# A macaron block on one core: the causal mask moves from TensorE products to selects on GpSimd behind the exponential, and the mixing is issued in seven pieces

## The chip, the core and the metric

One core of a Trainium2 chip runs the whole program. The metric is device microseconds (us) of one execution, the median of several. Engines are named as in the profile: PE is TensorE (PEld its weight loads), DVE is VectorE, ACT is ScalarE, POOL is GpSimd, SP is SyncE, which here only issues DMAs (SPq is its queue).

## The reference, cut to what matters

The block is a feed-forward layer with experts, an attention layer and a second feed-forward layer. Only the attention changes. It has 4 batches of 1024 tokens and 16 heads; three attentions over the same queries are mixed with gates. Two of them, with latent keys and with window keys, are causal; the third, over 64 chosen tokens, is not.

```python
def _attn(q, k, v, causal):
    scale = 1.0 / math.sqrt(q.shape[-1])
    s = jnp.einsum('bhqd,bhkd->bhqk', q, k) * scale
    if causal:
        mask = jnp.tril(jnp.ones((Tq, Tk), dtype=bool))
        s = jnp.where(mask, s, jnp.finfo(s.dtype).min)
    return jnp.einsum('bhqk,bhkd->bhqd', jax.nn.softmax(s, axis=-1), v)
...
out = g[:, 0] * a1 + g[:, 1] * a2 + g[:, 2] * a3
out = out.transpose(0, 2, 1, 3).reshape(B, T, N_HEAD * V_HEAD)
return out @ w_proj
```

## The kernel before

The attention works through 16 groups, each of one batch and four heads (HG = 4, j = 0 to 3). `group_plan()` writes one order of steps for a group, and each engine walks this one list, picking the steps that are its own. The list has, for each head, the scores `("S", j, k, p, c)`, with k the kind of keys (0 latent, 1 window, 2 chosen), p the tile of 128 keys (0 to 7) and c the half of 512 queries; the products with the values `("PV", j, p)`; and at its end `("OUT", j)`, in which DVE copies the sum of the head out of psO (line 1793). Between these stand fillers: maxima of the next head (`MAX`, `MERGE`, `MAXROW`), projections of the next group (`G`), their rotations (`ROPE` and `JOIN` on POOL, with a conversion on ACT at line 1852 between the two), the output products (`G out`), and `INVERT` and `MIX`. A filler is given a place on a scale on which each head has length 1: `INVERT` at 0.45, `MIX` at 0.9, both in head 0.

Scores are computed with the keys on the partitions. PE forms a tile in three products (lines 2006 to 2008); where the tile touches the diagonal, a fourth product (line 2010, `mask`) adds a large negative number to the entries of later keys. ACT takes the exponential out of the PSUM ring `psS` of two banks into one of three buffers `prob` (line 1914). `values(j, p)` (line 2030) multiplies the buffer by V into `psO`. Which PV follows which tile of scores is set by `PV_AFTER`. Tile p writes the buffer that tile p - 3 used, so its exponential waits for that PV.

```python
PV_AFTER = {2: (0, 1), 4: (2, 3), 6: (4, 5), 7: (6, 7)}
PROBS = 3
```

`MIX` belongs to the group before. When its four heads are done, SP stores the sums of the softmax to memory, loads them again in one small tile, DVE inverts them and multiplies the gates (`INVERT`, lines 1748 and 1749), SP stores the result to `s_inverses` (line 1534) and loads it in three DMAs of 512 KB, spread over partitions, into `o_inv` (line 1539; the source is `s["inverses"][..].unsqueeze(1).broadcast_to([HG, DV, T])`). `mix_group` on POOL (lines 1457 to 1469) waits until all three have landed (`inverse_in`), and then runs three multiplications, two additions and two steps that write the two fp16 halves of `mix`. SP waits for `mix_done` before it moves the outputs of the next heads into `o_val`, and PE before the output products, which stand in head 3. After the last group DVE runs `mix_group`, as POOL does for the others.

POOL also runs `copy_values(j)`, at the step `chosen_o` of head j, and `add_result` (line 1637), which issues the DMAs of the output; each waits in POOL's one queue, in the order of the list.

Of the kernel before, what the change touches and what calls it, by code (L numbers as in the profile page):

```python
# [25 lines left out]
P = 128  # L26
# [78 lines left out]
def constants():  # L105

    ident = np.eye(P, dtype=np.float32)
    upto = np.triu(np.ones((P, P), np.float32))
    inv = (1.0 / np.power(10000.0, np.arange(0, ROPE, 2) / ROPE)).astype(np.float32)
    angle = np.outer(np.arange(T, dtype=np.float32), inv)  # L110
    cos, sin = np.cos(angle), np.sin(angle)
    big = (32768.0 * ident).astype(np.float16)
    later = np.arange(P)[:, None] < np.arange(P)[None, :]
    hide = np.where(later, -65504.0, 0.0).astype(np.float16)
    return {
        "c_ident": ident,
        "c_upto": upto,
        "c_expert": np.tile(np.arange(E, dtype=np.float32), (P, GT)),
        "c_who": 1.0 + np.arange(N, dtype=np.float32).reshape(NT, P).T,
        "c_keep": np.tile(np.arange(KEEP, dtype=np.float32), (P, 1)),  # L120
        "c_cosT": np.tile(cos.T, (HG, 1)).astype(np.float32),
        "c_sinT": np.tile(sin.T, (HG, 1)).astype(np.float32),
        "c_cos": cos.astype(np.float32),
        "c_sin": sin.astype(np.float32),
        "c_shift": np.stack([np.stack([np.full((HG, T), SHIFT if r == k else 0.0, np.float16) for r in range(3)])
                             for k in range(3)]),
        "c_mask": np.concatenate([big, hide], axis=1),
        "c_hide": np.concatenate([np.zeros((P, BANK - P)), np.where(later, -3.0e38, 0.0)], axis=1).astype(np.float32),
    }
# [1027 lines left out]
PV_AFTER = {2: (0, 1), 4: (2, 3), 6: (4, 5), 7: (6, 7)}  # L1157
PROBS = 3

# [111 lines left out]
def group_plan():  # L1271

    queues = [spread(with_ropes(PROJECT, 1), *JOBS_SPAN), [(0.45, ("INVERT",)), (0.9, ("MIX",))], []]
# [63 lines left out]
def attention(nc, consts, s):  # L1337
# [7 lines left out]
    with ExitStack() as ctx:  # L1345
# [10 lines left out]
        ident, mask = sb("ident", [P, P]), sb("mask", [P, 2, P], F16)  # L1356
# [36 lines left out]
        m_seen, hidden = sem("m_seen"), sem("hidden")  # L1393
# [6 lines left out]
        CONSTS = 16 * (5 + 3)  # L1400
# [14 lines left out]
        row_jobs = [n + 1 for n, x in enumerate(jobs) if x[0] == "MAXROW"]  # L1415

# [39 lines left out]
        def mix_group(engine, n):  # L1456

            engine.wait_ge(inverse_in, n * 48 + 48)
            for k in range(3):
                engine.tensor_tensor(o_val[:, k, :], o_val[:, k, :], o_inv[:, k, :], ALU.mult).then_inc(weighed, 1)  # L1460
            engine.wait_ge(weighed, n * 5 + 3)
            engine.tensor_tensor(o_val[:, 0, :], o_val[:, 0, :], o_val[:, 1, :], ALU.add).then_inc(weighed, 1)
            engine.wait_ge(weighed, n * 5 + 4)
            engine.tensor_tensor(o_val[:, 0, :], o_val[:, 0, :], o_val[:, 2, :], ALU.add).then_inc(weighed, 1)

            engine.wait_ge(weighed, n * 5 + 5)
            engine.tensor_tensor(mix[:, 0, :], o_val[:, 0, :], zero[:, :].broadcast_to([P, T]), ALU.add).then_inc(mix_done, 1)
            engine.wait_ge(mix_done, n * 2 + 1)
            engine.tensor_tensor(mix[:, 1, :], o_val[:, 0, :], mix[:, 0, :], ALU.subtract).then_inc(mix_done, 1)
# [4 lines left out]
        def _(sp):  # L1474
            sp.dma_start(ident[:, :], consts["c_ident"]).then_inc(const_in, 16)
            sp.dma_start(mask[:, :, :], consts["c_mask"].rearrange("p (a q) -> p a q", a=2)).then_inc(const_in, 16)
# [122 lines left out]
        def _(pool):  # L1599
# [82 lines left out]
        def _(dve):  # L1682
# [125 lines left out]
            mix_group(dve, B * G)  # L1808
# [111 lines left out]
        def _(pe):  # L1920
# [78 lines left out]
            def scores(j, k, p, c, u):  # L1999
# [5 lines left out]
                diagonal = a == p * P  # L2005
# [52 lines left out]
            for batch_ in range(B):  # L2058
                for n in (batch_ * G + g for g in range(G)):
                    a = d = done = u = heads = 0  # L2060
                    for x in plan:
# [37 lines left out]
                        elif kind == "PV":  # L2099
# [6 lines left out]
                            pe.wait_ge(exp_done, n * NU + unit_of[(j, WINDOW_KEYS, p, HB - 1)] + 1)  # L2106
                            values(j, p).then_inc(pv_mm, 1)
# [58 lines left out]
```

## Time and profile before

| quantity | value |
|---|---|
| time before, median of 3 runs | 3383.77 us (3373.76 to 3385.34) |
| the profiled execution, its time | 3377.8 us |
| its span | 3376.0 us |
| instructions | 51794 |
| mean granted clock of TensorE | 0.923 of full speed |
| PE busy | 2897.0 us (86%) |
| DVE, ACT, POOL busy | 51%, 40%, 30% |

The attention is the part from about 720 to 2957 us; the feed-forward layers lie on both sides of it. Lines of the program are those of the kernel before. A group of the attention takes about 139 us. An engine that is busy 99% of a stretch sets its length, unless the work itself waits inside; an idle engine costs only where another waits for it.

### The profile page before, as it was taken

The page shows a single profiled execution, that of the slowest core. Times are in us where ns is not written, and L with a number is a line of the kernel's source. Part 1 is how long each engine was busy: PE and PEld are TensorE (multiplying, and loading weights), DVE is VectorE, ACT ScalarE, POOL GpSimd, SP SyncE. Part 2 cuts the span into 40 slices and gives each one's busy share as a digit, 9 for nine tenths or more (in the row PEclk, how much of TensorE's full clock was granted, in tenths as well). Part 3 has the DMA queues.
Part 4 walks back from the last instruction along what each step waited for, and adds up shares of the span by engine and source line. Part 5 has one row for each costly group of instructions (what it writes and reads, how often), then busy time and mean ns, then how long its engine had stood idle before and what let it go on. Part 6 is the DMA issues. An engine that isn't in the chain of part 4 may idle for free. (4 is left out here: it accounts for less than half of the span.)

```text
span 3376.0 us, 51794 instructions
## 1 busy us (share of the span) xinstructions
PE 2897.0 (86%) x19005; PEld 1538.6 (46%) x19005; DVE 1731.0 (51%) x4437; ACT 1341.8 (40%) x2799; POOL 1022.5 (30%) x775
## 2 busy tenths in 40 slices
PE   5499552489999999999999999999999999914898
PEld 4377432234444444444444444444444444413676
DVE  5555363245555555555554555555555555524643
ACT  2255230134444444444444444444444444401343
POOL 3622110321314223143231432314223142315522
PEclk9999775689999999999999999999999999955899
DMA  5553422323151441413415234141441514454541
GB/s 197 170 172 86 115 90 63 94 84 95 42 130 51 103 102 48 127 59 98 105 45 129 68 87 108 42 128 50 107 102 46 122 51 109 106 130 150 164 117 19
DMA packets 191436, 329.94 MB, mean 98 GB/s; under 512 B 50686, under 2 KB 138298, under 8 KB 184536
## 3 DMA queue, kind: packets, MB, share of 16 engines
q1 hardware_dynamic: 154220, 283.32, 28.3%
q0 software_dynamic: 34176, 41.96, 7.2%
q8 instruction: 149, 2.44, 0.3%
q10 hardware_dynamic: 2795, 1.45, 0.1%
q14 instruction: 96, 0.78, 0.1%
HBM read 166.04 MB, written 73.12 MB: 71 GB/s over the span
## 5 line engine op out<-in xcount | busy, mean ns | idle before, releaser
L1914 ACT ACTIVATE a_prob<-a_psS 128x512 f32<-128x512 f32 (+3 forms) x1536 | 734.1, 490 | 762.1 <-PE a_psS L2010 550.7
L1729 DVE CUSTOM_DVE_ANT_0 a_psM<-a_psM,a_hide 128x128 f32<-128x128 f32 (+3 forms) x1040 | 508.4, 499 | 338.3 <-PE a_psM L1995 335.2
L2030 PE MATMUL a_psO<-a_prob,a_V 128*33 128x512 f32 (+3 forms) x3072 | 575.1, 494 | 0.0
L1732 DVE TENSOR_REDUCE a_parts<-a_psM 128x1 f32<-128x512 f32 x520 | 357.4, 687 | 140.4 <-PE a_psM L1995 137.9
L1460 POOL TENSOR_TENSOR a_o_val<-a_o_val,a_o_inv 128x1024 f32<-128x1024 f32 x48 | 111.5, 2349 | 620.0 <-DMA a_o_inv<-s_inverses 620.0
L2006 PE MATMUL a_psS<-a_Q,a_KW 99*128 99x512 f16 (+3 forms) x768 | 256.7, 334 | 41.5 <-ACT a_prob L1914 37.1
L2006 PE MATMUL a_psS<-a_Q,a_K 99*128 99x512 f16 (+3 forms) x768 | 256.6, 334 | 11.9 <-DMA a_Q<-a_max_rows 9.9
L2007 PE MATMUL a_psS<-a_Q,a_KW 96*128 96x512 f16 (+3 forms) x768 | 254.7, 332 | 0.0
L2007 PE MATMUL a_psS<-a_Q,a_K 96*128 96x512 f16 (+3 forms) x768 | 253.7, 330 | 0.0
L2008 PE MATMUL a_psS<-a_Q,a_KW 96*128 96x512 f16 (+3 forms) x768 | 252.5, 329 | 0.0
L2008 PE MATMUL a_psS<-a_Q,a_K 96*128 96x512 f16 (+3 forms) x768 | 251.1, 327 | 0.0
L1995 PE MATMUL a_psM<-a_K,a_Q 96*128 96x512 f16 (+3 forms) x780 | 239.7, 334 | 12.8 <-DMA a_K<-s_kr 12.7
L2030 PEld LDWEIGHTS a_psO<-a_prob,a_V 128*33 128x33 f32 x3072 | 146.2, 110 | 227.8 <-issue 173.5
L1995 PE MATMUL a_psM<-a_KW,a_Q 96*128 96x512 f16 (+3 forms) x780 | 248.7, 336 | 0.7 <-DVE a_parts L1729 0.7
L2010 PE MATMUL a_psS<-a_mask 128*128 128x128 f16 x1024 | 225.8, 221 | 0.0
L1706 DVE SCALAR_TENSOR_TENSOR a_parts<-a_psG,a_cos 128x512 f32<-128x512 f32 (+1 forms) x162 | 96.8, 598 | 245.0 <-PE a_psG L1928 208.2
L1637 POOL DMA_DIRECT2D s_x<-a_o_inv x64 | 77.1, 1219 | 330.2 <-ACT a_o_inv L1817 281.6
L1793 DVE COPY a_o_raw<-a_psO 128x1024 f32<-128x1024 f32 x64 | 78.4, 1225 | 184.1 <-PE a_psO L2030 182.2
L1729 DVE DVE_READ_ACCUMULATOR2_ANT a_parts<- 128x1 f32 x1040 | 146.6, 141 | 0.1
L1928 PE MATMUL a_psG<-a_XB,a_W 128*128 128x512 f16 x582 | 141.9, 380 | 2.8 <-DVE a_Qs L1692 2.8
L2006 PEld LDWEIGHTS a_psS<-a_Q,a_KW 99*128 99x128 f16 x768 | 75.0, 98 | 141.1 <-ACT a_prob L1914 103.4
L1995 PEld LDWEIGHTS a_psM<-a_KW,a_Q 96*128 96x128 f16 x780 | 74.8, 98 | 137.3 <-DVE a_parts L1732 42.0
(343 smaller groups left out, 4810.1 us busy)
## 6 DMA issues: line engine op xcount, KB each, us to landing
a_Q<-a_Qs SPq DMA_DIRECT2D x204, 128.0 KB, 3.0
a_KW<-a_Ws SPq DMA_DIRECT2D x204, 128.0 KB, 2.7
a_o_inv<-s_inverses SPq DMA_DIRECT2D x51, 512.0 KB
a_W<-s_wsplit SPq DMA_DIRECT2D x18, 1024.0 KB, 5.3
a_XB<-s_xt SPq DMA_DIRECT2D x18, 1024.0 KB, 7.4
a_K<-s_kr SPq DMA_DIRECT2D x68, 256.0 KB, 3.8
1w<-in_L_ffn_W SPq DMA_DIRECT2D x16, 1024.0 KB, 8.3
a_o_val<-a_o_raw SPq DMA_DIRECT2D x128, 128.0 KB
```

Of the source, the lines that this page charges most:

```text
L1460: engine.tensor_tensor(o_val[:, k, :], o_val[:, k, :], o_inv[:, k, :], ALU.mult).then_inc(weighed, 1)
L1706: dve.scalar_tensor_tensor(into[:, by_cos, :], half, scale, cos[:, c * BANK:c * BANK + n], ALU.mult, ALU.mult)
L1729: ins = dve.tensor_tensor_reduce(scored, scored, hide[:, BANK - w:BANK], 1.0, -3.0e38, ALU.add, ALU.max, parts[:, k, c, i:i + 1])
L1732: ins = dve.tensor_reduce(parts[:, k, c, i:i + 1], scored, AX, ALU.max)
L1914: act.activation(prob_of(p)[:, k, at - p % PROBS * P:end - p % PROBS * P], tile, ACT.Exp, scale=EXP_SCALE).then_inc(exp_done, 1)
L1928: last = pe.matmul(out, l, r, start=(i == 0), stop=(i == len(terms) - 1))
L1995: last = pe.matmul(psM[:, buf, 0:w], Q[0:D, j, 0, i * P:(i + 1) * P], keys[0:D, j, 0, c * BANK:c * BANK + w], start=True, stop=True)
L2006: pe.matmul(out, keys[:, j, 0, tile], Q[:, j, 0, cols], start=True, stop=False)
L2007: pe.matmul(out, keys[0:D, j, 0, tile], Q[0:D, j, 1, cols], start=False, stop=False)
L2008: last = pe.matmul(out, keys[0:D, j, 1, tile], Q[0:D, j, 0, cols], start=False, stop=not diagonal)
L2010: last = pe.matmul(psS[:, u % RING, a - c * BANK:a - c * BANK + P], mask[:, 1, :], mask[:, 0, :], start=False, stop=True)
L2030: last = pe.matmul(psO[64 * k:64 * k + DV + 1, a:(c + 1) * BANK], V[:, k, j, p, :], prob_of(p)[:, k, a - p % PROBS * P:(c + 1) * BANK - p ...
```

## The change

The fourth product of the scores and its constant go. Instead POOL writes zeros into the probabilities of later keys: `mask_later` waits for the exponential of the window keys' diagonal tile and runs one `affine_select` over the diagonal block of both kinds of keys (128 partitions x 2 x 128). It is issued on POOL at the step of the window scores of tile p that touch the diagonal, and PE waits for it (`causal`) before each PV. That makes 8 selects a head, 32 a group, 512 in all. `MIX` becomes seven steps, one for each operation, at 0.70, 0.76 and so on to 1.06, in POOL's queue between the selects. PV 5 moves from behind tile 6 to behind tile 7. `copy_values` of the last head moves from `chosen_o` to `OUT`. The rest of the diff is the removal of the mask's constant and its load.

```diff
-PV_AFTER = {2: (0, 1), 4: (2, 3), 6: (4, 5), 7: (6, 7)}
+PV_AFTER = {2: (0, 1), 4: (2, 3), 6: (4,), 7: (5, 6, 7)}
 PROBS = 3
+MIX_PIECES = 7
...
-    queues = [spread(with_ropes(PROJECT, 1), *JOBS_SPAN), [(0.45, ("INVERT",)), (0.9, ("MIX",))], []]
+    queues = [spread(with_ropes(PROJECT, 1), *JOBS_SPAN), [(0.45, ("INVERT",))] + [(0.7 + 0.06 * i, ("MIX", i)) for i in range(MIX_PIECES)], []]
...
+        def mask_later(engine, n, j, p):
+
+            own = slice((p - p % PROBS) * P, (p - p % PROBS) * P + P)
+            engine.wait_ge(exp_done, n * NU + unit_of[(j, WINDOW_KEYS, p, (p * P) // BANK)] + 1)
+            engine.affine_select(prob_of(p)[:, :, own], prob_of(p)[:, :, own], [[0, 2], [1, P]], ALU.is_ge, 0.0, base=0,
+                                 channel_multiplier=-1).then_inc(causal, 1)
...
-        def mix_group(engine, n):
-
-            engine.wait_ge(inverse_in, n * 48 + 48)
-            for k in range(3):
-                engine.tensor_tensor(o_val[:, k, :], o_val[:, k, :], o_inv[:, k, :], ALU.mult).then_inc(weighed, 1)
...
+        def mix_piece(engine, n, piece):
+
+            if piece < 3:
+                engine.wait_ge(inverse_in, n * 48 + 48)
+                engine.tensor_tensor(o_val[:, piece, :], o_val[:, piece, :], o_inv[:, piece, :], ALU.mult).then_inc(weighed, 1)
+            elif piece < 5:
+
+                engine.wait_ge(weighed, n * 5 + piece)
+                engine.tensor_tensor(o_val[:, 0, :], o_val[:, 0, :], o_val[:, piece - 2, :], ALU.add).then_inc(weighed, 1)
...
+                        if x[0] == "S" and x[2] == WINDOW_KEYS and x[4] == (x[3] * P) // BANK:
+                            mask_later(pool, n, x[1], x[3])
...
-                            mix_group(pool, n)
+                            mix_piece(pool, n, x[1])
...
-                        if x[0:2] == ("G", "chosen_o"):
-
-                            pool.wait_ge(g_act, n * NA + (FA + chosen_o_act(x[2])))
-                            pool.wait_ge(pv_mm, n * NPV + (x[2] + 1) * GT)
-                            copy_values(x[2])
+                        if x[0:2] == ("G", "chosen_o") and x[2] < HG - 1 or x == ("OUT", HG - 1):
+
+                            j = x[2] if x[0] == "G" else x[1]
+                            pool.wait_ge(g_act, n * NA + (FA + chosen_o_act(j)))
+                            pool.wait_ge(pv_mm, n * NPV + (j + 1) * GT)
+                            copy_values(j)
...
-                last = pe.matmul(out, keys[0:D, j, 1, tile], Q[0:D, j, 0, cols], start=False, stop=not diagonal)
-                if diagonal:
-                    last = pe.matmul(psS[:, u % RING, a - c * BANK:a - c * BANK + P], mask[:, 1, :], mask[:, 0, :],
-                                     start=False, stop=True)
+                last = pe.matmul(out, keys[0:D, j, 1, tile], Q[0:D, j, 0, cols], start=False, stop=True)
...
                             pe.wait_ge(exp_done, n * NU + unit_of[(j, WINDOW_KEYS, p, HB - 1)] + 1)
+                            pe.wait_ge(causal, n * NPV + (j * GT + p + 1))
                             values(j, p).then_inc(pv_mm, 1)
```

POOL's queue at the start of a group, before: the last copy of values, then the whole mixing (o_val and o_inv), then the copy of values of head 0 and the first rotation.

```order
L1645 COPY a_V<-a_Vs 128x2x8x32
L1460 TENSOR_TENSOR a_o_val<-a_o_val,a_o_inv 128x1024 x3
L1462 TENSOR_TENSOR a_o_val<-a_o_val 128x1024
L1464 TENSOR_TENSOR a_o_val<-a_o_val 128x1024
L1467 TENSOR_TENSOR a_o_inv<-a_o_val,a_zero 128x1024
L1469 TENSOR_TENSOR a_o_inv<-a_o_val,a_o_inv 128x1024
L1643 TENSOR_TENSOR a_VC<-a_CVs,a_half 128x2x32
```

The same place in POOL's queue now. The five selects ahead are those of tiles 0 to 4 of head 0; the single ones between the pieces of the mixing are those of tiles 5, 6 and 7, and the last is that of tile 0 of head 1.

```order
L1651 COPY a_V<-a_Vs 128x2x8x32
L1419 AFFINE_SELECT a_prob<-a_prob 128x2x128 x5
L1465 TENSOR_TENSOR a_o_val<-a_o_val,a_o_inv 128x1024 x2
L1419 AFFINE_SELECT a_prob<-a_prob 128x2x128
L1465 TENSOR_TENSOR a_o_val<-a_o_val,a_o_inv 128x1024
L1419 AFFINE_SELECT a_prob<-a_prob 128x2x128
L1469 TENSOR_TENSOR a_o_val<-a_o_val 128x1024
L1419 AFFINE_SELECT a_prob<-a_prob 128x2x128
L1469 TENSOR_TENSOR a_o_val<-a_o_val 128x1024
L1473 TENSOR_TENSOR a_o_inv<-a_o_val,a_zero 128x1024
L1476 TENSOR_TENSOR a_o_inv<-a_o_val,a_o_inv 128x1024
L1419 AFFINE_SELECT a_prob<-a_prob 128x2x128
```

The selects of tiles 5, 6 and 7 of head 0 now stand behind two, three and four pieces of the mixing. PE at the end of head 0 before: PV 4 (33x512) and PV 5 (33x384), the scores of tile 7 with their mask products, the chosen keys (KC), then PV 6 and PV 7.

```order
L2030 MATMUL a_psO<-a_prob,a_V 33x512 x2
L2030 MATMUL a_psO<-a_prob,a_V 33x384 x2
L2082 MATMUL a_psG<-a_ident,a_maxima 24x128
L2006 MATMUL a_psS<-a_Q,a_K 128x128
L2007 MATMUL a_psS<-a_Q,a_K 128x128
L2008 MATMUL a_psS<-a_Q,a_K 128x128
L2010 MATMUL a_psS<-a_mask 128x128
```

The end of head 0 on PE now, from the last product of tile 7 on.

```order
L2017 MATMUL a_psS<-a_Q,a_KW 128x128
L2024 MATMUL a_psS<-a_Q,a_KC 64x512 x2
L2026 MATMUL a_psS<-a_Q,a_KC 64x512 x2
L2028 MATMUL a_psS<-a_Q,a_KC 64x512 x2
L1938 MATMUL a_psG<-a_XB,a_W 128x512 x6
L2036 MATMUL a_psO<-a_prob,a_V 33x384 x2
L2036 MATMUL a_psO<-a_prob,a_V 33x256 x2
L2036 MATMUL a_psO<-a_prob,a_V 33x128 x2
```

PV 5, 6 and 7 now follow each other directly, each behind its own wait for a select.

## Rows read from the trace of the kernel before

**Rows 1.** The page: busy tenths of PE and its granted clock in 40 slices.
```profile
PE   5499552489999999999999999999999999914898
...
PEclk9999775689999999999999999999999999955899
```

**Rows 2.** Busy time by stretch: us, each engine busy (instructions), granted clock, DMA share, GB/s.
```profile
720.00:2957.00 2237.00, 2181.75 (x14117) 987.41 (x14116) 1205.70 (x3179) 1010.27 (x2042) 687.37 (x540) 0.99 0.33 86
```

**Rows 3.** Timeline of PE: start us, us; tile 7 of head 0 with its mask products.
```profile
1297.30 0.22 PE L2006 MATMUL a_psS<-a_Q,a_K 99*128 99x128 f16 x1
...
1297.47 0.22 PE L2010 MATMUL a_psS<-a_mask 128*128 128x128 f16 x1
1297.53 0.22 PE L2006 MATMUL a_psS<-a_Q,a_KW 99*128 99x128 f16 x1
```

**Rows 4.** Waits in total: engine and line, what it waited for, us, times, longest.
```profile
POOL a_o_val L1460 <- DMA a_o_inv<-s_inverses: 620.0, 16, 73.6
```

**Rows 5.** Timeline of POOL in one group, with the idle time before and its releaser.
```profile
1264.14 0.60 POOL L1645 COPY a_V<-a_Vs 128x512 f32<-128x512 f32 x1
1300.82 6.96 POOL L1460 TENSOR_TENSOR a_o_val<-a_o_val,a_o_inv 128x1024 f32<-128x1024 f32 x3 [36.08 <-DMA a_o_inv<-s_inverses]
1307.87 2.35 POOL L1462 TENSOR_TENSOR a_o_val<-a_o_val 128x1024 f32<-128x1024 f32 x1
...
1314.70 2.13 POOL L1469 TENSOR_TENSOR a_o_inv<-a_o_val,a_o_inv 128x1024 f16<-128x1024 f32 x1
```

**Rows 6.** Timeline of DVE in the same group, and line 1793 in a late group.
```profile
1279.99 0.94 DVE L1748 RECIPROCAL a_sums<-a_sums 96x128 f32<-96x128 f32 x1
...
1300.77 1.23 DVE L1793 COPY a_o_raw<-a_psO 128x1024 f32<-128x1024 f32 x1
...
2851.98 1.23 DVE L1793 COPY a_o_raw<-a_psO 128x1024 f32<-128x1024 f32 x1
```

**Rows 7.** Timeline of SP's DMA issues, same group; then POOL's mixing of the last such group.
```profile
1282.82 1.71 SPq L1539 DMA_DIRECT2D a_o_inv<-s_inverses  x3
...
2852.22 6.96 POOL L1460 TENSOR_TENSOR a_o_val<-a_o_val,a_o_inv 128x1024 f32<-128x1024 f32 x3 [36.29 <-DMA a_o_inv<-s_inverses]
```

**Rows 8.** DMA queues from 1285 to 1299 us: packets, MB, share of 16 engines.
```profile
q1 hardware_dynamic: 362, 1.45, 25.2%
```

**Rows 9.** Timeline of PE at the end of head 0, same group (four products per PV).
```profile
1297.82 1.47 PE L1928 MATMUL a_psG<-a_XB,a_W 128*128 128x512 f16 x6
...
1299.90 0.82 PE L2030 MATMUL a_psO<-a_prob,a_V 128*33 128x256 f32 x8
```

**Rows 10.** Groups of instructions by form: count, busy us, mean ns, idle before, releaser.
```profile
L2006 PE MATMUL a_psS<-a_Q,a_KW 99*128 99x128 f16 x128 | 28.4, 222 | 28.5 <-ACT a_prob L1914 28.5
```

**Rows 11.** Timelines of PE and ACT in head 1: the wait behind the mixing.
```profile
1321.39 0.23 PE L2006 MATMUL a_psS<-a_Q,a_KW 99*128 99x128 f16 x1 [1.68 <-ACT a_prob L1914]
...
1320.11 1.06 ACT L1852 ACTIVATE a_Qs<-a_parts 128x1024 f16<-128x1024 f32 x1 [6.06 <-POOL a_parts L1622]
```

**Rows 12.** Stretches behind waits of PE, columns as in rows 2.
```profile
1322.00:1326.00 4.00, 4.00 (x12) 1.47 (x11) 1.82 (x4) 0.70 (x2) 1.82 (x2) 0.57 0.00 0
...
1039.00:1049.00 10.00, 9.91 (x28) 3.13 (x28) 2.96 (x6) 2.14 (x5) 4.10 (x3) 0.50 0.03 8
...
2990.00:3001.50 11.50, 4.88 (x24) 3.45 (x24) 6.42 (x6) 1.79 (x3) 1.74 (x2) 0.50 0.00 0
```

**Rows 13.** Timeline of PE: the longest wait behind the attention.
```profile
2996.62 4.02 PE L1970 MATMUL a_psM<-a_w_out,a_o_inv 128*128 128x256 f16 x18 [42.38 <-DVE a_o_inv L1469]
```

**Rows 14.** Operations of POOL by form, columns as in rows 10.
```profile
L1645 POOL COPY a_V<-a_Vs 128x512 f32<-128x512 f32 x68 | 41.3, 607 | 0.0
L1643 POOL TENSOR_TENSOR a_VC<-a_CVs,a_half 128x64 f32<-128x64 f32 x68 | 19.7, 289 | 369.4 <-ACT a_oc_raw L1857 276.3 <-PE a_psO L2030 93.1
L1621 POOL TENSOR_TENSOR a_parts<-a_parts 128x512 f32<-128x512 f32 x68 | 86.1, 1267 | 102.9 <-DVE a_parts L1707 102.9
```

**Rows 15.** Exponentials on ACT by form, columns as in rows 10.
```profile
L1914 ACT ACTIVATE a_prob<-a_psS 128x128 f32<-128x128 f32 x256 | 66.8, 275 | 197.6 <-PE a_psS L2010 195.6
```

**Rows 16.** Line 1460 alone: duration ns min/median/max.
```profile
L1460 POOL TENSOR_TENSOR a_o_val<-a_o_val,a_o_inv x48: 2335/2348/2365, 734.3 to 2856.8; 128x1024 f32<-128x1024 f32 x48
```

More of the change, by code:

```diff
@@ L111, in constants @@
     cos, sin = np.cos(angle), np.sin(angle)
-    big = (32768.0 * ident).astype(np.float16)
     later = np.arange(P)[:, None] < np.arange(P)[None, :]
-    hide = np.where(later, -65504.0, 0.0).astype(np.float16)
     return {
@@ L126, in constants @@
                              for k in range(3)]),
-        "c_mask": np.concatenate([big, hide], axis=1),
         "c_hide": np.concatenate([np.zeros((P, BANK - P)), np.where(later, -3.0e38, 0.0)], axis=1).astype(np.float32),
@@ L1355, in attention @@
         K99 = D + 3
-        ident, mask = sb("ident", [P, P]), sb("mask", [P, 2, P], F16)
+        ident = sb("ident", [P, P])
         hide = sb("hide", [P, BANK], BF16)
@@ L1392, in attention @@
         s_mm, exp_done, pv_mm = sem("s_mm"), sem("exp_done"), sem("pv_mm")
-        m_seen, hidden = sem("m_seen"), sem("hidden")
+        m_seen, hidden, causal = sem("m_seen"), sem("hidden"), sem("causal")
         w_out_in, w_out_hi, w_out_lo, result_in, o_zeroed = (sem(n) for n in ("w_out_in", "w_out_hi", "w_out_lo", "result_in", "o_zeroed"))
@@ L1399, in attention @@
         set_, set_sums, inverted = sem("set"), sem("set_sums"), sem("inverted")
-        CONSTS = 16 * (5 + 3)
+        CONSTS = 16 * (4 + 3)
         plan, first = group_plan(), first_plan()
@@ L1454, in attention @@
         w_q, w_dk, w_dv = weights(W_Q, QL, HL, 3), weights(W_DK, KL, HL), weights(W_DV, KL, HL)
-        def mix_group(engine, n):
-            engine.wait_ge(inverse_in, n * 48 + 48)
-            for k in range(3):
-                engine.tensor_tensor(o_val[:, k, :], o_val[:, k, :], o_inv[:, k, :], ALU.mult).then_inc(weighed, 1)
[L1461 to L1469, printed above, removed]
+        def mix_piece(engine, n, piece):
[5 more added lines that the diff above has]
+                engine.tensor_tensor(o_val[:, 0, :], o_val[:, 0, :], o_val[:, piece - 2, :], ALU.add).then_inc(weighed, 1)
+            elif piece == 5:
+                engine.wait_ge(weighed, n * 5 + 5)
+                engine.tensor_tensor(mix[:, 0, :], o_val[:, 0, :], zero[:, :].broadcast_to([P, T]), ALU.add).then_inc(mix_done, 1)
+            else:
+                engine.wait_ge(mix_done, n * 2 + 1)
+                engine.tensor_tensor(mix[:, 1, :], o_val[:, 0, :], mix[:, 0, :], ALU.subtract).then_inc(mix_done, 1)
         block = ctx.enter_context(nc.Block())
@@ L1475, in _ @@
             sp.dma_start(ident[:, :], consts["c_ident"]).then_inc(const_in, 16)
-            sp.dma_start(mask[:, :, :], consts["c_mask"].rearrange("p (a q) -> p a q", a=2)).then_inc(const_in, 16)
             sp.dma_start(parts4[:, 0, 0, :], consts["c_hide"]).then_inc(const_in, 16)
@@ L1807, in _ @@
             dve.wait_ge(set_, 2)
-            mix_group(dve, B * G)
+            for piece in range(MIX_PIECES):
+                mix_piece(dve, B * G, piece)
         @block.scalar
@@ L2004, in scores @@
                 cols = slice(a, (c + 1) * BANK)
-                diagonal = a == p * P
                 pe.matmul(out, keys[:, j, 0, tile], Q[:, j, 0, cols], start=True, stop=False)
                 pe.matmul(out, keys[0:D, j, 0, tile], Q[0:D, j, 1, cols], start=False, stop=False)
-                last = pe.matmul(out, keys[0:D, j, 1, tile], Q[0:D, j, 0, cols], start=False, stop=not diagonal)
-                if diagonal:
-                    last = pe.matmul(psS[:, u % RING, a - c * BANK:a - c * BANK + P], mask[:, 1, :], mask[:, 0, :],
-                                     start=False, stop=True)
+                last = pe.matmul(out, keys[0:D, j, 1, tile], Q[0:D, j, 0, cols], start=False, stop=True)
                 return last
```

## The prediction, made before the changed kernel ran

> **What bounds the kernel now.** I read the page first. Its row of busy tenths shows PE at nine tenths through the attention, with the clock at its full level in nearly every slice [rows 1]. The busy time by stretch says the same in numbers: from 720 to 2957 us PE is busy 2181.75 of 2237 us at a granted clock of 0.99, while DVE has 1205.70, ACT 1010.27 and POOL 687.37 [rows 2]. So in the attention every microsecond of PE that is removed shortens the kernel, every wait of PE lengthens it, and POOL has time to spare on average. Averages don't say when POOL is free, so the list of waits comes next. POOL waits 620.0 us in 16 waits for one thing, the landing of `o_inv` [rows 4]. The timeline of one group shows the place: POOL ends its last copy at 1264.7, stands for 36.08 us, and begins the mixing at 1300.82 [rows 5]. Nothing waits for POOL there today. In the same microsecond DVE copies head 0 out of psO, 1300.77 [rows 6], so the inverses land when PE is at the very end of head 0; in the last of the 16 groups the two times are 2852.22 and 2851.98 [rows 6, 7]. That coincidence decides this case.
>
> What makes the landing so late? DVE inverts at 1279.99 [rows 6], at its place in its own order; SP issues the three loads from 1282.82 on [rows 7]; from 1285 to 1299 us they move 1.45 MB and occupy 25.2% of the 16 DMA engines [rows 8], four engines' worth throughout, about 104 GB/s. By that rate three times 512 KB take 15 us. Nothing that PE does is in this chain, and the change doesn't touch it.
>
> **The mask products.** In the timeline of PE the operations of tile 7 start one after the other, 1297.30 to 1297.53 for three score products and a mask product [rows 3]: 0.23 / 4 = 0.057 us each (the 0.22 us of a row is latency, not rate). 1024 of them are 58 us. Those of head 0 (256) are counted with the stall below, since the end of head 0 will be set by POOL; the other 768 give 768 x 0.057 = 44 us, on PE's own path. At tile 7 the exponential takes 275 ns [rows 15] and PE's three products 0.17, so a little of this will turn into a wait for ACT. I leave that to the range.
>
> **The selects.** 512 operations of 128 x 256 elements appear in no row. From below: a two-input operation on 64 elements takes 289 ns. From above: one on 512 elements takes 1267 ns; a copy of 512 takes 607 ns [rows 14]. Halfway between 64 and 512 elements by size the two-input form gives 0.71 us; half the copy is about 0.3. A select reads one input but compares as well: I take 0.5 us, and keep 0.29 and 1.27 for the range. Their total, 512 x 0.5 = 256 us on POOL's 687, leaves it below half busy, so their throughput costs nothing. Only lateness can. The Trainium skill, GPSIMD Engine Reference, section 4.1 Engine selection, says that one-input elementwise work on GpSimd runs at roughly line rate while two-input work is about twice as slow; that would put the select nearer to 0.35 us, an estimate, and lower the total below by 7 us. The copy and the two-input row above agree with it.
>
> **The wait at PV 5 of head 0.** This is the large term. In POOL's order the selects of tiles 5, 6 and 7 of head 0 now stand behind pieces 0 and 1, piece 2, and piece 3. Piece 0 waits for the same landing as the mixing did. PE comes to PV 5 well before: today PV 6 begins at 1299.90 [rows 9]; without 16 mask products (0.91) and with PV 5 deferred (four passes of 384 columns at the same rate, 0.64), PE would stand at PV 5 at about 1298.4. From the landing on the chain is: three multiplications 6.96, a gap of 0.09 and an addition of 2.35, which ends 9.40 us after the landing [rows 5]; three selects, 1.5; then the handover to PE and PV 7 (four passes of 128 columns, 0.21), 0.3. PV 5 and PV 6 fit in between. That is 11.2 us from the landing to the end of head 0, which today comes at the landing less 0.15 (the mean of 0.05 and 0.24). The landing itself comes 0.35 earlier in the group, since six mask products stand ahead of `INVERT`. So head 0 grows by 11.2 + 0.15 - 0.35 = 11.0 us, its own 16 mask products already included, and 16 groups give +176 us. Behind PE wait ACT (no scores), DVE (no maxima) and the copy at `OUT`; the next landing is timed from the group's own end, so nothing is won back in the next group. Without this cover problem the pieces would cost nothing: POOL is idle there.
>
> **The wait in head 1 that goes.** Today the whole mixing runs to 1316.8 [rows 5], the first rotation starts behind it, ACT waits 6.06 us for it at line 1852, and PE 1.68 us for the exponential queued behind that [rows 11]. By form, this wait of the 128-wide window product is 28.5 us in total [rows 10]. Each is followed by a stretch at the lower clock, as at 1322 (0.57 in 4 us) and 1039 (0.50 in 10 us) [rows 12]; the 0.99 of the whole attention [rows 2] is worth 0.01 x 2237 = 22 us. With the change the pieces end about 17.5 us after the landing, while PE begins head 1 about 11.2 after it and needs that rotation some 19 us later. So this wait goes: -50 us.
>
> **The clock behind the new wait.** PE stands still for most of the 12 us from PV 5 to PV 7. Behind its wait of 42.38 us PE began at 2996.62 [rows 13] and had the lower clock until about 3001.5 [rows 12]: 4.9 us of work at 1.2 instead of 2.4 GHz, a cost of about 2.5. The two other stretches give 1.7 and 5. I take 2.5 us a group, +40 us. The Trainium skill, TensorE: Matmul & The Clock Gate, Part 1, has the same two levels, the lower one after idling and the higher one after sustained work; by that rule too every group would pay once, and this trace agrees even for waits of 1.7 us.
>
> **The tail of the heads.** In heads 1 and 2 the chosen scores (about 0.65, from 1297.82 + 1.47 to 1299.90 [rows 9]) and PV 5 and PV 6 (0.64 and 0.43) lie between tile 7 and PV 7, more than exponential plus select (about 1.2). In head 3 the chosen scores stand earlier and 1.07 us remain: about 0.3 us a group, +5 us. A JOIN (2.1 us) ahead of the select of tile 6 in head 1 is covered by PV 4 and a projection.
>
> **Sum.** 176 - 44 - 50 + 40 + 5 = +127 us on the profiled execution's 3377.8: 3505 us. Its time lies 6 us under the median of the runs, inside their spread, and I forecast 3505. About 0.5% (17 us) is what a measurement of this kernel can tell from no change.
>
> **The rivals.**
> *The landing is early enough (faster).* If `o_inv` landed before PE asks for PV 5, the gain would be 58 + 50 = 108 us, 3270 us. The wait falls one for one with an earlier landing: 8 us earlier, at 1293, the kernel would break even. For it speaks only that the place of the pieces assumes so. Against it stand 16 waits of the same length and the four engines' rate. The Trainium skill, DMA: Bandwidth & Descriptors, "Queues, rings and completion order", ties the number of engines to the access pattern's outermost dimension, here 4; the 25.2% agree. 4% for faster, 3% for a draw with a landing some 7 to 9 us early.
> *Milder.* Selects at 0.29 us (-10), the clock back as early as at 1322 (1.7 instead of 2.5 us a group, -13), and PE's other small waits absorbed in the pause (-10, an estimate from the waits above 0.5 us at the head of a few groups) give about 3470. 18%.
> *Heavier.* Selects at 1.27 us: +37; the long stretch of 10 us at the lower clock each time: +40; selects late at PV 6 and PV 7 of heads 1 to 3: up to 3 x 0.5 us a group, +24. Half of it is likelier than all: 3560 to 3600. It decides from a select above 1 us. 15%.
> *DVE and POOL in each other's way.* The durations of POOL's mixing, 2335 to 2365 ns whatever DVE does [rows 16], show no contention. If selects doubled to 1.0 us, three per group on the chain would cost +24: 3529, inside the range. The Trainium skill, GPSIMD Engine Reference, section 8 Key points, says that GpSimd shares its SBUF interfaces with VectorE and names contention; no row here shows it.
> *The forecast itself*, 3475 to 3555: 60%.
>
> The range takes the milder case and the nearer half of the heavier one: 3455 to 3575. Faster 0.04, same 0.03, slower 0.93.
>
> **What would show it.** The waits after the change should have PE's PV (its weight load) waiting for POOL's select, about 16 times 7 us at PV 5 and 2 to 3 us at PV 6 and at PV 7, some 180 us in total; POOL should still wait for the landing 16 times, some 30 us each, now with selects queued behind. PE busy falls by the mask products, the granted clock in the attention falls below 0.99, the 128-wide window product no longer waits at head 1, and the select has a row of 0.3 to 0.7 us. I am wrong if POOL's first piece starts well before PE reaches PV 5, or if the wait of head 1 stays.

## The result, and the profile after

The changed kernel takes 3526.93 us (median of 4 runs, 3524.55 to 3527.50) against 3383.24 us before: the ratio is 1.0429 (95% interval 1.0409 to 1.0449), slower by 144 us. The forecast was 3505 (3455 to 3575), slower.

The page after: PE is busy 82% of a span of 3525.4 us instead of 86%, and its granted clock drops to 0.95 in the attention. In microseconds PE is busy 2889.1 where it was 2897.0: 1024 products are gone, and more of the rest runs at the lower clock. In busy time by stretch (columns as in [rows 2]):

```profile
720.00:3107.00 2387.00, 2171.61 (x13094) 920.89 (x13092) 1201.87 (x3178) 1004.70 (x2040) 886.48 (x1047) 0.95 0.31 81
```

All of the loss lies there: 2387 us where there were 2237. The waits show the new one, and the select has its row (line, operation, count, busy us, mean ns, idle before):

```profile
POOL a_prob L1419 <- ACT a_prob L1924: 910.5, 363, 28.8
...
POOL a_o_val L1465 <- DMA a_o_inv<-s_inverses: 218.3, 16, 15.1
...
PE a_psO L2036 <- POOL a_prob L1419: 170.1, 64, 8.6
```

```profile
L1419 POOL TENSOR_SCALAR_AFFINE_SELECT a_prob<-a_prob 128x256 f32<-128x256 f32 x512 | 216.5, 424 | 910.6 <-ACT a_prob L1924 910.5
```

Before, PE waited for POOL nowhere. Now it does 170.1 us. POOL still waits 16 times for the landing, but 13.6 us each time instead of 38.8 [rows 4], because the selects of tiles 0 to 4 now stand ahead and take the first part of the idle time. The row of the 128-wide window product, whose wait in head 1 was 28.5 us [rows 10], has none left:

```profile
L2015 PE MATMUL a_psS<-a_Q,a_KW 99*128 99x128 f16 x128 | 28.3, 221 | 0.0
```

Of the 64 waits for a select, 48 are at PV 5, 6 and 7 of head 0 (7.1, 1.2 and 1.6 us in the mean) and 16 at PV 7 of head 3 (0.7).

Here is POOL's timeline at the end of head 0 of one group, then PE's and DVE's in the same microseconds; these answer to [rows 5, 6, 9].

```profile
1335.34 4.63 POOL L1465 TENSOR_TENSOR a_o_val<-a_o_val,a_o_inv 128x1024 f32<-128x1024 f32 x2 [12.77 <-DMA a_o_inv<-s_inverses]
1339.93 0.41 POOL L1419 TENSOR_SCALAR_AFFINE_SELECT a_prob<-a_prob 128x256 f32<-128x256 f32 x1
1340.30 2.34 POOL L1465 TENSOR_TENSOR a_o_val<-a_o_val,a_o_inv 128x1024 f32<-128x1024 f32 x1
1342.60 0.41 POOL L1419 TENSOR_SCALAR_AFFINE_SELECT a_prob<-a_prob 128x256 f32<-128x256 f32 x1
1342.97 2.34 POOL L1469 TENSOR_TENSOR a_o_val<-a_o_val 128x1024 f32<-128x1024 f32 x1
1345.27 0.41 POOL L1419 TENSOR_SCALAR_AFFINE_SELECT a_prob<-a_prob 128x256 f32<-128x256 f32 x1
```

```profile
1332.71 1.47 PE L1938 MATMUL a_psG<-a_XB,a_W 128*128 128x512 f16 x6
1340.48 1.50 PE L2036 MATMUL a_psO<-a_prob,a_V 128*33 128x384 f32 x4 [6.30 <-POOL a_prob L1419]
1343.15 1.07 PE L2036 MATMUL a_psO<-a_prob,a_V 128*33 128x256 f32 x4 [1.17 <-POOL a_prob L1419]
1345.82 0.65 PE L2036 MATMUL a_psO<-a_prob,a_V 128*33 128x128 f32 x4 [1.60 <-POOL a_prob L1419]
```

```profile
1346.50 1.22 DVE L1802 COPY a_o_raw<-a_psO 128x1024 f32<-128x1024 f32 x1 [10.96 <-PE a_psO L2036]
```

PE is at PV 5 at 1334.2 and stands for 6.30 us, until the select behind the two first pieces ends; PV 6 and PV 7 wait for one piece and one select each. From the landing (1335.34) to the copy (1346.50) it is 11.16 us. The stretches behind its first product, columns as before:

```profile
1340.40:1346.50 6.10, 3.25 (x13) 0.78 (x14) 0.00 (x1) 0.00 (x0) 6.10 (x5) 0.50 0.00 0
1346.50:1351.00 4.50, 4.50 (x13) 1.74 (x13) 2.46 (x5) 1.64 (x3) 4.34 (x3) 0.50 0.00 0
1351.00:1354.00 3.00, 3.00 (x16) 1.40 (x14) 1.19 (x6) 2.06 (x5) 1.56 (x2) 0.95 0.20 44
```

The first 4.5 us of head 1 run at 1.2 GHz, although PE is busy throughout. By the granted clock between the two copies, head 1 has 3.7 to 7.0 us at that level in every group, 5.0 in the mean.

**A ledger by head.** The copy of psO (line 1793 before, 1802 after) marks the end of each head. The differences of its start times, averaged over all 16 groups (15 for head 0 and for the group, so that a row need not add up exactly), say where the time went. Here they are for every kernel of this study, in us; the names are those of the experiments below:

| kernel | head 0 | head 1 | head 2 | head 3 | group |
|---|---|---|---|---|---|
| before | 37.01 | 38.89 | 32.60 | 32.62 | 141.1 |
| after | 48.07 | 37.92 | 32.08 | 32.45 | 150.5 |
| late_mix | 36.43 | 36.77 | 32.08 | 32.45 | 137.5 |
| pieces_alone | 37.03 | 38.65 | 32.60 | 32.62 | 140.8 |
| no_product | 36.41 | 39.05 | 32.03 | 31.90 | 139.4 |
| early_after | 38.83 | 37.17 | 32.08 | 32.45 | 140.4 |
| early_before | 37.03 | 35.06 | 32.60 | 32.62 | 137.3 |
| early_late | 36.43 | 36.42 | 32.08 | 32.45 | 137.4 |
| two_selects | 49.79 | 38.08 | 32.08 | 32.93 | 152.9 |
| late_product | 37.13 | 36.92 | 32.63 | 33.15 | 139.8 |
| wide_early | 36.44 | 35.61 | 32.08 | 32.46 | 136.6 |
| wide_late | 36.44 | 36.14 | 32.08 | 32.45 | 136.9 |
| pv_old | 48.52 | 34.49 | 32.03 | 32.46 | 147.5 |
| wide_pvold | 36.07 | 34.51 | 32.03 | 32.46 | 135.1 |

A group took 141.1 us before, not about 139. After against before: +11.06, -0.97, -0.52, -0.17, in all +9.4 us a group. For 16 groups that is 150 us, where the spans of the two profiled executions differ by 149.

### The profile page after: what moved, and what is told of

Read it like the earlier page. It is cut to its first block and busy times, and to the rows that moved or that the text cites. A ratio compares the mean times of both kernels' runs of the same rounds, so it can differ in the third digit from the quotient of the medians.

```text
span 3525.4 us, 50706 instructions
## 1 busy us (share of the span) xinstructions
PE 2889.1 (82%) x17981; PEld 1472.2 (42%) x17981; DVE 1728.3 (49%) x4437; ACT 1336.5 (38%) x2799; POOL 1223.4 (35%) x1287
## 3 DMA queue, kind: packets, MB, share of 16 engines
q8 instruction: 143, 2.34, 0.3%
## 5 line engine op out<-in xcount | busy, mean ns | idle before, releaser
L2036 PE MATMUL a_psO<-a_prob,a_V 128*33 128x512 f32 (+3 forms) x3072 | 601.0, 508 | 170.1 <-POOL a_prob L1419 170.1
L1419 POOL TENSOR_SCALAR_AFFINE_SELECT a_prob<-a_prob 128x256 f32<-128x256 f32 x512 | 216.5, 424 | 910.6 <-ACT a_prob L1924 910.5
L2016 PE MATMUL a_psS<-a_Q,a_K 96*128 96x512 f16 (+3 forms) x768 | 260.3, 339 | 0.0
L1802 DVE COPY a_o_raw<-a_psO 128x1024 f32<-128x1024 f32 x64 | 78.4, 1225 | 368.7 <-PE a_psO L2036 366.4
L2017 PE MATMUL a_psS<-a_Q,a_K 96*128 96x512 f16 (+3 forms) x768 | 257.9, 336 | 0.0
L1738 DVE DVE_READ_ACCUMULATOR2_ANT a_parts<- 128x1 f32 x1040 | 147.5, 142 | 0.1
L2015 PEld LDWEIGHTS a_psS<-a_Q,a_K 99*128 99x128 f16 x768 | 76.3, 99 | 161.7 <-ACT a_prob L1924 80.2
L1938 PE MATMUL a_psG<-a_NB,a_W 96*128 96x512 f16 (+1 forms) x390 | 118.8, 417 | 27.4 <-DMA a_SB<-s_sel 27.4
```

Source lines behind the costliest of these rows:

```text
L1419: engine.affine_select(prob_of(p)[:, :, own], prob_of(p)[:, :, own], [[0, 2], [1, P]], ALU.is_ge, 0.0, base=0, channel_multiplier=-1).then ...
L1738: ins = dve.tensor_tensor_reduce(scored, scored, hide[:, BANK - w:BANK], 1.0, -3.0e38, ALU.add, ALU.max, parts[:, k, c, i:i + 1])
L1938: last = pe.matmul(out, l, r, start=(i == 0), stop=(i == len(terms) - 1))
L2036: last = pe.matmul(psO[64 * k:64 * k + DV + 1, a:(c + 1) * BANK], V[:, k, j, p, :], prob_of(p)[:, k, a - p % PROBS * P:(c + 1) * BANK - p ...
```

## The experiments

The theory: the landing of the inverses, queued on POOL ahead of three selects, holds PE. The first rival: the selects themselves are too slow or too late wherever they stand. Ratios are to the kernel before on the same chip, with the 95% interval. The kernel before has medians from 3383 to 3393 us in the batches, so differences between times of different batches can be off by some 10 us; the ledger shows where they lie.

**late_mix.** The seven pieces behind all selects of head 0.

```diff
-[(0.7 + 0.06 * i, ("MIX", i)) for i in range(MIX_PIECES)]
+[(1.02 + 0.06 * i, ("MIX", i)) for i in range(MIX_PIECES)]
```

> The changed kernel with one number changed: the seven pieces of the mixing stand at 1.02 + 0.06 i instead of 0.70 + 0.06 i, so that all selects of head 0 are ahead of them in POOL's queue. My theory (the landing of the inverses, queued ahead of the selects of tiles 5 to 7, costs 11.2 us a group, and the lower clock behind it 2 to 3): both terms go, PE's waits for a select at head 0 fall from about 9 us a group to under 1, and the mask products stay saved. The wait of head 1 for the rotation comes back, since the mixing again fills POOL up to it. So 3383 less 35 to 58, plus up to 20: 3325 to 3365 us. The rival (the selects themselves are too slow or too late wherever they stand): 3480 us or more, with the wait of PV for POOL still above 100 us in total.

Measured: 3323.14 us, ratio 0.982 (0.980 to 0.9841). That is 2 us below my range. One number turns a loss of 4.3% into a gain of 1.8%, and the rival is out. Its waits:

```profile
POOL a_o_val L1465 <- DMA a_o_inv<-s_inverses: 42.7, 16, 6.0
...
PE a_psO L2036 <- POOL a_prob L1419: 11.1, 16, 0.7
```

```profile
L2015 PE MATMUL a_psS<-a_Q,a_KW 99*128 99x128 f16 x128 | 28.3, 221 | 10.2 <-ACT a_prob L1924 10.2
```

Here PE waits 11.1 us for 512 selects, all of it at PV 7 of head 3. Head 0 falls from 48.07 to 36.43. The wait of head 1 came back only in part: 10.2 us in total where [rows 10] had 28.5, because the first rotation now stands ahead of the last two pieces.

**no_product.** The kernel before without the fourth product and without any causal mask in the probabilities.

```diff
-                last = pe.matmul(out, keys[0:D, j, 1, tile], Q[0:D, j, 0, cols], start=False, stop=not diagonal)
-                if diagonal:
-                    last = pe.matmul(psS[:, u % RING, a - c * BANK:a - c * BANK + P], mask[:, 1, :], mask[:, 0, :],
-                                     start=False, stop=True)
+                last = pe.matmul(out, keys[0:D, j, 1, tile], Q[0:D, j, 0, cols], start=False, stop=True)
```

> The kernel before with the fourth product of the scores left out and nothing in its place: the causal mask is missing from the probabilities, the rest is computed as before. It measures what the products are worth on PE's path. At 0.057 us each, 1024 of them: 58 us less, 3325 us. The rival (at narrow tiles PE then waits for ACT's exponentials, as head 2 of the changed kernel suggests with 0.56 us saved instead of 0.91): about 36 us less, 3347 us, with PE's waits for line 1914 longer than before.

Measured: 3353.99 us, ratio 0.9915 (0.9897 to 0.9933), 32 us less: near the rival's 36, far from 58. Heads 0, 2 and 3 save 0.60, 0.57 and 0.72, mean 0.63, where 16 products at 0.057 would give 0.91. Head 1 saves nothing; the wait of its 128-wide window product grows from 28.5 to 34.2 us in total. The wait of PE's weight loads (PEld) for the exponential goes from 141.1 us to 188.8:

```profile
PEld a_psS L2006 <- ACT a_prob L1914: 188.8, 425, 3.6
```

**pieces_alone.** The kernel before with the mixing in seven pieces at 0.70 + 0.06 i; mask products as before, no selects.

```diff
-[(0.45, ("INVERT",)), (0.9, ("MIX",))]
+[(0.45, ("INVERT",))] + [(0.7 + 0.06 * i, ("MIX", i)) for i in range(MIX_PIECES)]
```

> The kernel before with the mixing in seven pieces at 0.70 + 0.06 i and nothing else changed: mask products stay on PE, no selects. My theory: the pieces harm only through the selects queued behind them, so this is the kernel before within 0.3% (3373 to 3393 us), with POOL waiting for the landing some 36 us a group as before and the wait of PE in head 1 unchanged. The rival (spreading the mixing itself delays or speeds the chain, through SP's wait for it or through the rotations): a difference of more than 15 us, faster if the wait in head 1 goes with it.

Measured: 3382.61 us, ratio 0.9994 (0.9978 to 1.0011), no change, and the wait of head 1 is as before (PE waits 37.6 us in total for the exponentials before a tile of scores, 37.1 before). The pieces do harm only through what stands behind them.

**early_after.** The changed kernel with the inverses in 12 loads.

```diff
-                    sp.dma_start(o_inv[:, k, :], s["inverses"][GATE[k]].unsqueeze(1).broadcast_to([HG, DV, T])).then_inc(inverse_in, 16)
+                    for j in range(HG):
+                        sp.dma_start(o_inv[j * DV:(j + 1) * DV, k, :],
+                                     s["inverses"][GATE[k], j:j + 1, :].broadcast_to([DV, T])).then_inc(inverse_in, 16)
```

> The changed kernel with the inverses loaded by 12 DMAs of 128 KB, one for each head and kind of keys, instead of 3 of 512 KB; the outermost dimension of each is 32 partitions instead of 4 heads. If more DMA engines then share the work, the last lands about 8 to 9 us earlier (issues of 0.57 us each, 6.9 us in all, plus some 2.5 to land, against 18 us now). My theory: the end of head 0 follows the landing one for one until PE itself is the limit, so 8.5 us a group come back, and the lower clock behind the shorter wait costs less: 3527 - 136 - 20 = 3370 us (3350 to 3395). The rival (the loads are bound by something else, or the selects are the limit): 3500 us or more.

Measured: 3360.20 us, ratio 0.9921 (0.9898 to 0.9944): faster than before. The issues, the landing and the copy in one group:

```profile
1283.82 5.41 SPq L1546 DMA_DIRECT2D a_o_inv<-s_inverses  x12
```

```profile
1293.16 4.65 POOL L1465 TENSOR_TENSOR a_o_val<-a_o_val,a_o_inv 128x1024 f32<-128x1024 f32 x2 [4.53 <-DMA a_o_inv<-s_inverses]
```

```profile
1304.10 1.22 DVE L1804 COPY a_o_raw<-a_psO 128x1024 f32<-128x1024 f32 x1 [2.50 <-PE a_psO L2038]
```

The last load lands 9.3 us after the first issue instead of 17.6 in the changed kernel (1317.76 to 1335.34), 8.2 us earlier, and head 0 is 9.2 us shorter. From 1286 to 1293 us the queue occupies 68.2% of the 16 engines where it had 25.2% [rows 8]:

```profile
q1 hardware_dynamic: 472, 1.26, 68.2%
```

The edit makes the outermost dimension 32 instead of 4, and 12 loads out of three; no run separates the two. The Trainium skill, DMA: Bandwidth & Descriptors, "Why a DMA increments its semaphore by 16 and not by 1", has the number of engines as the largest up to 16 that divides both outer dimensions. Both traces agree with it: the share of four engines with 4, far more with 32. The earlier landing moved the end of head 0 nearly one for one, as the theory wants.

**early_before.** The same 12 loads in the kernel before.

> The kernel before with the 12 smaller loads of the inverses and nothing else changed. It isolates what the earlier landing is worth without selects: the mixing begins some 8.5 us earlier in POOL's queue, so the rotation of head 1 is no longer late. I priced that wait with its lower clock at 50 us: 3386 - 50 = 3336 us (3325 to 3350), with the 28.5 us of waits of the 128-wide window product near zero and the granted clock of the attention near 1.00. If the wait has another cause: 3380 us or more.

Measured: 3306.09 us, ratio 0.975 (0.9722 to 0.9777). The direction holds, the size was too small: head 1 loses 3.83 us, 61 us in all and not 50, and the granted clock of the attention is 1.00:

```profile
720.00:2894.00 2174.00, 2150.58 (x14110) 982.38 (x14106) 1205.08 (x3178) 1012.41 (x2040) 688.13 (x540) 1.00 0.36 88
```

PE's idle time in head 1 falls from 2.1 us a group to 0.1, and the rest is the clock: before, 10 of the 16 groups had 3.1 to 10.2 us of head 1 at 1.2 GHz, 53 us in all, which cost 26; here no group has any. Behind the last group DVE waits 10.4 us for the landing where it waited 19.2 before, and that makes 9 more. 61 and 9 us are nearly the difference of the spans (3304.2 against 3376.0); against the median of its own batch (3392.82) the gain is 87, the rest being the spread of the kernel before. No selects are needed for any of it.

**early_late.** Both remedies in one.

> Both remedies in one: pieces at 1.02 + 0.06 i and the 12 smaller loads. In the kernel with the late pieces alone POOL still waits 42.7 us in total for the landing and PE 10.2 us in total at head 1. My theory: both vanish, and nothing else is left to gain, so 3323 - 10 = 3313 us (3305 to 3323). The rival (a PE that is freed there meets another wait, ACT's exponentials): no change against 3323.

Measured: 3309.19 us, ratio 0.976 (0.9733 to 0.9787). That lies in my range, but it is no better than early_before, though its mask products are gone: heads 0, 2 and 3 save 0.60, 0.52 and 0.17, and head 1 costs 1.36 more. ACT's timeline in head 1 shows one reason, the conversion that waits for POOL's rotation:

```profile
1299.55 1.06 ACT L1864 ACTIVATE a_Qs<-a_parts 128x1024 f16<-128x1024 f32 x1 [4.95 <-POOL a_parts L1630]
```

**two_selects.** The changed kernel with each select issued twice.

```diff
+            engine.wait_ge(causal, 2 * (n * NPV + j * GT + p) + 1)
+            engine.affine_select(prob_of(p)[:, :, own], prob_of(p)[:, :, own], [[0, 2], [1, P]], ALU.is_ge, 0.0, base=0,
+                                 channel_multiplier=-1).then_inc(causal, 1)
...
-                            pe.wait_ge(causal, n * NPV + (j * GT + p + 1))
+                            pe.wait_ge(causal, 2 * (n * NPV + (j * GT + p + 1)))
```

> The changed kernel with each select issued twice, the second behind the first (the second changes nothing in the result). A select takes 0.42 us in the profile of the changed kernel, some 0.5 with the wait between the two. My theory: at head 0 the chain from the landing has three more of them, +1.5 us a group, +24 us; at PV 7 of the later heads up to 0.3 to 0.5 us each, up to +20: 3527 + 24 to 44 = 3550 to 3570 us. If the selects were bound by POOL's total time, 512 x 0.42 = 215 us more busy would show much more: 3600 us and above. If the waits were not on the selects' chain: 3527.

Measured: 3563.72 us, ratio 1.0502 (1.0472 to 1.0532), inside my range; by the ledger 2.4 us a group, 38 us more than the changed kernel. Head 0 grows by 1.72 and head 3 by 0.48, head 2 by nothing: POOL is busy 207 us longer (241 with the waits between the pairs, 512 times 0.47), and that cost time only where a PV stands close behind.

**late_product.** late_mix with the mask products put back, selects kept.

> The kernel with the late pieces (1.02 + 0.06 i) with the mask products put back on PE, the selects kept (the mask is then applied twice). There is no wait for a landing in the way, so it prices the 1024 products by themselves. By the rate that I used, 0.057 us each: +58, 3381 us. By what leaving them out of the kernel before gave (32 us, to which its longer wait at head 1, 34.2 instead of 28.5, and its clock add some 9): +41, 3364 us. If ACT hides most of them: under 3350 us.

Measured: 3358.48 us, ratio 0.9911 (0.9881 to 0.9942), 35 us more than late_mix by the medians, 32 by the spans, a little under my second number: 0.70, 0.55 and 0.70 us in heads 0, 2 and 3, mean 0.65, and 0.15 in head 1.

**wide_early, wide_late, wide_pvold and pv_old.** Pieces at 1.02 + 0.10 i, with the 12 loads and without; then the PV order of before, in wide_early and in the changed kernel.

```diff
-PV_AFTER = {2: (0, 1), 4: (2, 3), 6: (4,), 7: (5, 6, 7)}
+PV_AFTER = {2: (0, 1), 4: (2, 3), 6: (4, 5), 7: (6, 7)}
```

> The 12 smaller loads, and the seven pieces at 1.02 + 0.10 i. In the kernel with both remedies head 1 takes 36.42 us where the kernel before with the same early landing takes 35.06; ACT there waits 5.0 us for the rotation of head 1, in front of which five pieces (11.9 us) stand in POOL's queue. With the wider spacing two of them (4.7 us) stand behind it. If that is the cause: head 1 back to 34.5 to 35.1 us, 16 x 1.3 to 1.9 = 21 to 31 us less than 3309, that is 3278 to 3288 us, and ahead of the mask-product kernel with early loads (3306). If the selects themselves delay head 1: 3305 to 3310.

Measured: 3297.24 us, ratio 0.9725 (0.9700 to 0.9750). That is 9 us above my range and 8 under the rival's: head 1 falls by 0.81 to 35.61, so the rotation behind the pieces was part of the cost and not all.

> The changed kernel with only the pieces moved, to 1.02 + 0.10 i, the loads as they are. The landing comes 2.7 us after head 0 here, but with four pieces or fewer ahead of the rotation it should still be in time: 3323 - 16 x 1.5 = about 3300 us (3285 to 3310), head 1 at 35.0 to 35.5 us. If the late landing keeps POOL behind: 3320 or more.

Measured: 3314.26 us, ratio 0.9773 (0.9745 to 0.9801). That is 4 us above my range. Head 1 takes 36.14 in the mean: 35.6 to 35.9 in 11 of the 16 groups, near wide_early's 35.6, but 36.2 to 36.9 in four and 39.13 in the first. Only the loads differ from wide_early, so the late landing still costs time in some groups.

> The kernel with 12 smaller loads and pieces at 1.02 + 0.10 i, with the PV order of before. No landing is in the way, so this shows what deferring PV 5 is worth by itself. It gives ACT 0.64 us more between tiles 6 and 7, but leaves 0.64 less between tile 7 and PV 7 for exponential and select, which in head 3 (1.07 us to spare, of some 1.2 wanted) should make PE wait 0.6 longer: +10 us against the same kernel with PV 5 deferred. If ACT's side weighs more: -5 to -10 us.

Measured: 3270.86 us, ratio 0.9649 (0.9621 to 0.9676), the fastest kernel of the study, and 26 us under wide_early where I expected 10 over. Head 0 gains 0.37 and head 1 gains 1.10; head 3, where I placed the cost, does not move. With 34.51 head 1 is now under early_before (35.06) by what its products were worth. In the waits of PE for the chosen scores' bank the two differ, wide_early first, then wide_pvold:

```profile
PE a_psS L2026 <- ACT a_prob L1926: 16.7, 32, 0.8
```

```profile
PE a_psS L2026 <- ACT a_prob L1926: 3.1, 16, 0.2
```

Nearly all of the difference stands in head 1, 0.80 us in every group. Its end in wide_early, on PE and then on ACT:

```profile
1309.47 0.22 PE L2017 MATMUL a_psS<-a_Q,a_KW 99*128 99x128 f16 x1
...
1310.61 0.41 PE L2026 MATMUL a_psS<-a_Q,a_KC 99*64 99x512 f16 x2 [0.81 <-ACT a_prob L1926]
...
1311.38 1.47 PE L1940 MATMUL a_psG<-a_XB,a_W 128*128 128x512 f16 x6
```

```profile
1309.43 0.75 ACTq L1877 DMA_DIRECT2D a_Q<-a_max_rows  x1
1310.28 0.45 ACT L1926 ACTIVATE a_prob<-a_psS 128x128 f32<-128x128 f32 x2 [0.89 <-PE a_psS L2019]
```

The same place on PE in wide_pvold:

```profile
1304.52 1.46 PE L1940 MATMUL a_psG<-a_XB,a_W 128*128 128x512 f16 x6
1305.81 0.22 PE L2017 MATMUL a_psS<-a_Q,a_KW 99*128 99x128 f16 x1
...
1306.08 0.41 PE L2026 MATMUL a_psS<-a_Q,a_KC 99*64 99x512 f16 x2
```

The edit of `PV_AFTER` moves more than PV 5. `group_plan()` places the fillers anew, and in head 1 a projection (line 1940) that stood between the latent and the window scores of tile 7 now stands behind the chosen scores. Without it PE runs straight on to the chosen scores, and the bank that they need is still held: ACT begins the exponentials of tile 7 at 1310.28, when it has issued a DMA (0.75 us from 1309.43). In head 0 a projection moves behind the chosen scores too. In head 2, where PV 5 moves and no projection does, the deferral costs 0.05 us.

> The changed kernel with the PV order of before (PV 5 behind tile 6). The end of head 0 is set by POOL's chain from the landing in either order; PV 5 meets the wait first, and the chosen scores and a projection then fill part of the later gaps. My theory: no difference that matters, 3515 to 3535 us. If the deferral of PV 5 was what held down the wait: 3545 us or more. If it cost time: 3510 or less.

Measured: 3479.38 us, ratio 1.0270 (1.0242 to 1.0299), 48 us less than the changed kernel; my expectation of no change fell, and the deferral costs time, by more than I had allowed (3510 or less). Head 0 is 0.45 longer, but head 1 is 3.43 shorter. PE's timeline:

```profile
1328.38 1.50 PE L2036 MATMUL a_psO<-a_prob,a_V 128*33 128x384 f32 x4 [9.81 <-POOL a_prob L1419]
...
1332.72 0.41 PE L2024 MATMUL a_psS<-a_Q,a_KC 99*64 99x512 f16 x2
1332.96 0.39 PE L2026 MATMUL a_psS<-a_Q,a_KC 96*64 96x512 f16 x2
1333.18 0.38 PE L2028 MATMUL a_psS<-a_Q,a_KC 96*64 96x512 f16 x2
1333.40 0.82 PE L2036 MATMUL a_psO<-a_prob,a_V 128*33 128x256 f32 x8
```

There is one wait, and behind it PE has tile 7, a projection and the chosen scores to run while POOL works through the other pieces; PV 6 and PV 7 then find their selects done. The clock is back by 1332.7, before head 1 (0.57 from 1328.38 to 1332.7, 1.00 from there to 1336). With PV 5 deferred all of that work lies ahead of the wait, nothing is left to fill the gaps, and the lower clock runs on into head 1.

## Why the prediction came out as it did

**What bounds it, and the new wait: right in place and size.** The step said that head 0 grows by 11.0 us, from the landing plus 11.2. Measured are 11.06 and 11.16. late_mix removes the place, early_after moves the landing, two_selects lengthens the chain, and head 0 follows each time. The selects took 0.42 us, not 0.5, inside the bounds. The waits at PV 5 are 7.1 us in the mean (forecast: about 7), at PV 6 and PV 7 1.2 and 1.6 (forecast: 2 to 3). One sign was off: POOL's wait for the landing was to be some 30 us each and is 13.6. PE's arrival at PV 5 was forecast about one microsecond too early (2.1 us before the landing, where it is 1.2), which costs nothing.

**The mask products: mis-sized.** The step "0.057 us each, on PE's own path" took the full rate. no_product gives 0.63 us a head and late_product 0.65, some 0.04 each; over the three heads counted it is 30 us and not 44. I had seen that at narrow tiles ACT's exponential is slower than PE's products and left it to the range. It belonged in the sum.

**The wait in head 1 that goes: right, too small.** early_before prices it at 61 us against my 50. The 28.5 us of waits are the rows' own. The clock's share is 26 us where I took 22 from a mean rounded to 0.99, and "each is followed by a stretch at the lower clock" was wrong: it is so in 10 of 16 groups. With all of PE's idle time in head 1, 32 us and not only the 28.5, this makes 58 of the 61.

**The clock behind the new wait: right in size.** 5.0 us of head 1 at 1.2 instead of 2.4 GHz, in the mean of the groups, cost 2.5 us a group; the forecast had 2.5. But the long wait alone does not bring this cost into head 1: pv_old has the wait, and its head 1 has none of it (34.49 us at a clock of 1.00). The Trainium skill, TensorE: Matmul & The Clock Gate, Part 1, has the lower level after idling and the higher only after sustained work; the three stretches above agree.

**The deferral of PV 5: missed.** The prediction told the move and gave it no price in the sum, and I had not seen that two projections move with it. Without a landing in the way (wide_early, wide_pvold) the new order costs 1.10 us in head 1 and 0.37 in head 0. In the changed kernel it costs 48 us in all: 3.43 us in head 1, which are about these 1.1 and the clock's 2.5 that it brings there by putting all of PE's cover ahead of the wait, less 0.45 in head 0. Since the clock was in the sum already, the 1.1 us, 18 in all, are what the sum lacked. That is the largest part of the 22 us between the forecast's +127 and the 149 of the spans; the smaller saving by the products adds 14 and the tail 4, and the larger gain in head 1 takes 11 away, which comes to 25.

**The tail: mis-sized.** Head 3 costs 0.55 over no_product (32.45 against 31.90) where the sum had 0.3; in head 2 it is 0.05, as argued.

The parts of head 1 add up again: before 38.89, less the wait 3.83, less the products 0.6, plus the deferral 1.1, plus the clock 2.5 gives 38.06; measured 37.92.

Of the rivals, the early landing was the wrong account of this kernel and the right account of early_after, whose landing comes 8.2 us sooner; I had put the point of breaking even at 8 us, and it came out 0.8% under the kernel before, 9 us of it behind the last group. That selects and VectorE hinder each other found no support: a multiplication of the mixing takes 2.34 us after as it took 2.35 before, and DVE's copy of psO 1225 ns in both.

**Left open.** Of the 1.10 us that the deferral costs in head 1, 0.80 are the wait at the chosen scores. The other 0.30 show as no wait in the profile. That heads 2 and 3, where no projection moves, lose 0.05 and nothing speaks for the projection and not PV 5 itself, but no run moves one without the other. Nor does a run separate the shape of the 12 loads from their number.

## What to carry to other kernels

When work moves to an engine that is idle on average, read what that engine waits for in its queue: an in-order engine that stands 36 us for a DMA each round is not free for anything queued behind, and the price is the whole chain from the landing. Put short, urgent work ahead of the wait, not between its pieces, and shorten the wait itself; spreading a load that had occupied 4 of 16 DMA engines was worth 2.5% by itself. And keep some of the waiting engine's independent work behind the point where it waits. Where a plan is made by a program, compare the whole order before and after, since one moved step can move others.

## What the runs showed that I had not expected

A fourth product that takes 0.057 us by PE's rate was worth 0.04. Leaving it out lengthened the waits of PE's weight loads for the exponentials from 141.1 to 188.8 us; that the ring of two PSUM banks is why was not tested. The kernel with early loads and all its mask products (3306 us) equals the one with early loads and selects (3309 us), so the change of mask was worth nothing there until the order of PV and the spacing of the pieces were mended: then 3271 us, 3.5% under before, of which the early loads alone give 2.5.
